# One order of steps for attention and experts, five gates spread by TensorE, and a router that replaces its largest values

**Profiler page.** The page is one execution under the profiler, slowest core; times in us unless marked ns, Lnnn a source line. Parts: engine busy times, 40 slices in busy tenths (PEclk is TensorE's granted clock), DMA queues, the critical chain, the costliest instruction groups (busy, mean ns, idle before and its releaser), DMA issues.

```text
span 176.3 us, 2380 instructions; the slowest of 8 cores (160.7 to 176.3 us)
## 1 busy us (share of the span) xinstructions
PE 135.1 (77%) x755; PEld 88.4 (50%) x755; DVE 95.3 (54%) x263; ACT 63.0 (36%) x123; POOL 89.9 (51%) x90
## 2 busy tenths in 40 slices
PE   5389296362765437939979499999999859999992
PEld 2156253251554215717735286666666536666640
DVE  0575988937699974788706042994233305222221
ACT  3055915822602557744324101232324211222211
POOL 8702500944994874925545370555522537555520
PEclk9999859855555555585899966999999999999999
DMA  5966642262600000000475524700199999970002
GB/s 139 258 192 175 159 128 83 80 137 44 243 1 2 4 1 5 0 0 13 56 155 137 137 99 130 242 0 0 10 70 141 140 157 156 152 197 0 0 4 60
DMA packets 11678, 16.33 MB, mean 93 GB/s; under 512 B 1130, under 2 KB 6250, under 8 KB 11538
## 3 DMA queue, kind: packets, MB, share of 16 engines
q1 hardware_dynamic: 11246, 15.40, 40.7%
q10 hardware_dynamic: 420, 0.79, 1.6%
HBM read 14.73 MB, written 1.38 MB: 91 GB/s over the span
## 4 chain that ended last, share of the span: by engine, by line
PE 46%; DVE 20%; DMA 14%; issue 11%; POOL 4%; ACT 3%; SPq 0%; DVEq 0%; POOLq 0%; ACTq 0%
PE bank L434 13%; PE bank L450 6%; PE bank L451 6%; PE bank L452 6%; DMA gate_b<-gate_scr 6%; DVE q_diag L842 5%; POOL gated_hid L983 4%; DMA ctx_s<-in_ctxT 4%; DMA q_diag<-maxT_s 3%; DVE row_max L861 3%; PE bank L507 2%; PE bank L524 2%; PE bank L472 2%; PE bank L466 2%; DVE neg_max L867 2%
## 5 line engine op out<-in xcount | busy, mean ns | idle before, releaser
L983 POOL TENSOR_TENSOR gated_hid<-probs_h,gate_b 128x512 f32<-128x512 f32 x32 | 40.6, 1278 | 41.6 <-DMA gate_b<-gate_scr 25.7
L908 DVE TENSOR_TENSOR probs_h<-probs_l,bank 128x512 f32<-128x512 f32 x32 | 22.0, 688 | 49.5 <-PE bank L452 31.7
L450 PE MATMUL bank<-x_h,w_h 128*128 128x512 f32 x68 | 41.8, 614 | 0.1
L434 PE MATMUL bank<-gated_hid,w_s 128*128 128x512 f32 x68 | 35.6, 613 | 6.2 <-POOL gated_hid L983 6.2
L682 ACT ACTIVATE probs_l<-bank 128x512 f32<-128x512 f32 x34 | 20.2, 595 | 54.6 <-DVE probs_h L908 33.2
L451 PE MATMUL bank<-x_h,w_l 128*128 128x512 f32 x68 | 28.4, 418 | 0.0
L452 PE MATMUL bank<-x_l,w_h 128*128 128x512 f32 x68 | 28.2, 415 | 0.0
L434 PEld LDWEIGHTS bank<-gated_hid,w_s 128*128 128x128 f32 x68 | 12.7, 192 | 12.2 <-POOL gated_hid L983 8.4
L967 POOL TENSOR_TENSOR probs_l<-probs,probs_h 128x512 f16<-128x512 f32 x16 | 18.5, 1176 | 0.4 <-ACT probs_h L654 0.3
L450 PEld LDWEIGHTS bank<-x_h,w_h 128*128 128x128 f32 x68 | 13.9, 204 | 9.3 <-DVE probs_h L908 4.3
L451 PEld LDWEIGHTS bank<-x_h,w_l 128*128 128x128 f32 x68 | 13.8, 203 | 8.9 <-issue 7.5
(11 more groups left out here) (110 smaller groups left out, 191.3 us busy)
## 6 DMA issues: line engine op xcount, KB each, us to landing
gate_b<-gate_scr SPq DMA_DIRECT2D x4, 1024.0 KB, 20.6
gate_b<-gate_scr SPq DMA_DIRECT2D x2, 1280.0 KB, 27.9
w_s<-in_w2T SPq DMA_DIRECT2D x1, 1088.0 KB, 6.3
gate_b<-gate_scr SPq DMA_DIRECT2D x2, 512.0 KB, 10.3
gate_b<-in_w1T SPq DMA_DIRECT2D x2, 320.0 KB, 5.7
gate_b<-in_w3T SPq DMA_DIRECT2D x2, 320.0 KB, 7.0
x_s<-in_x SPq DMA_DIRECT2D x2, 256.0 KB, 5.9
gate_b<-gate_scr SPq DMA_DIRECT2D x2, 256.0 KB, 6.9
```

The lines of the kernel that those rows point to most:

```text
L434: pe.matmul(bank[Y[c]][:, 0:CH], w2_s[:, w, :], gated_hid[f % GATED][:, :], start=(s == 0), stop=(s == STEPS - 1)).then_inc(w2_mm, 1)
L450: pe.matmul(dst[:, :], hi[:, w, :], x2_h[:, at], start=True, stop=False)
L908: dve.tensor_tensor(dst[:, :], silu[f % 2][:, :], bank[H3[f % 2]][:, :], ALU.mult).then_inc(f_hid, 1)
L983: pool.tensor_tensor(gated_hid[f % GATED][:, :], hid[f % 2][:, :], gate_b[:, e, :], ALU.mult).then_inc(f_gated, 1)
```

**Timings so far.**

| | us |
|---|---|
| time, median of 3 runs (lowest to highest) | 176.94 (176.49 to 178.5) |
| profiled execution, its own time | 178.09 |
| its span, slowest core (all cores 160.7 to 176.3) | 176.3 |
| TensorE busy | 135.1 (77%) |
| VectorE, ScalarE, GpSimd busy | 95.3, 63.0, 89.9 |

**Reference program.**

```python
def _L0_xattn_ref(q, k, v, mask, wq, bq, wk, bk, wv, bv):
    qp = q @ wq.T + bq
    kp = k @ wk.T + bk
    vp = v @ wv.T + bv
    ...
    scores = jnp.einsum('bhqd,bhkd->bhqk', qh, kh) / np.sqrt(Dh).astype(np.float32)
    scores = scores - 10000.0 * (1.0 - mask[:, None, None, :])
    attn = jax.nn.softmax(scores, axis=-1)
    out = jnp.einsum('bhqk,bhkd->bhqd', attn, vh)
    ...
def _L0_ffn_ref(hidden_states, gate_w, expert_bias, w1, w2, w3, sw1, sw2, sw3):
    ...
    router_logits = x @ gate_w.T
    biased = router_logits + expert_bias
    _, sel = lax.top_k(biased, TOP_K)
    raw = jnp.take_along_axis(router_logits, sel, axis=-1)
    rw = jax.nn.softmax(raw.astype(jnp.float32), axis=-1).astype(x.dtype)
    g = jnp.zeros((T, E), x.dtype).at[jnp.arange(T)[:, None], sel].add(rw)
    for e in range(E):
        routed = routed + g[:, e:e + 1] * _swiglu(x, w1[e], w2[e], w3[e])
    shared = _swiglu(x, sw1, sw2, sw3)
    out = (shared + routed).reshape(B, S, Hd)
    return out
x = x + jnp.tanh(g_xattn[0]) * _L0_xattn_ref(_layernorm(x, axis=-1), ctx_1024, ...)
x = x + jnp.tanh(g_ffn[0]) * _L0_ffn_ref(_layernorm(x, axis=-1), L0_ffn_gate_w, ...)
```

**Modification.** The list of steps is now written out as one list for attention and experts. The experts' two up-projections (`up1`, `up3`) and the down-projection (`down`) are steps of their own. The router marks the four largest values by replacing them, without indices. The first chunk's gates of experts 0 to 4 are spread to all partitions by a matmul with rows of ones and copied by ScalarE; the others still come by DMA. The banks for the up-projections are a ring of three in the first chunk and of four in the second; `silu` and `hid` have buffers of their own. ScalarE converts the first weights (`w_high` 0) before the first keys. Core of the diff:

```diff
-GATE_GROUPS = ((0, 1), (1, 3), (3, 7), (7, 11), (11, EXPERTS))
+GEXP_SILU = (False, True)
+GATE_GROUPS = ((0, 2), (2, 5), (5, 8), (8, 12), (12, EXPERTS))
+EARLY = 5
...
+ORDER = [
+    ("ln1_stats", 0), ("ln1_scale", 0), ("router", 0, 6), ("rows", 0), ("w_high", 0), ("k_fast", 0),
+    ("w_rest", 0), ("xT", 0), ("ln1_stats", 1), ("q_fast", 0), ("k_slow", 1), ("q_slow", 1), ("v", 0),
+    ("small", 0), ("w_high", 1), ("diag", 0), ("scores", 0), ("w_high", 2), ("w_rest", 1), ("q_rest", 1),
...
+    ("st", 4), ("pv", 2), ("st", 5), ("st", 6), ("st", 7), ("norm", 0), ("k_rest", 2), ("pv", 3), ("pv", 4),
+    ("norm", 1), ("pv", 5), ("norm", 2), ("pv", 6), ("k_stack", 2), ("q_stack", 2), ("w2_load", 0), ("pv", 7),
+    ("v", 2), ("norm", 3), ("ln2_stats", 0), ("ln2_stats", 1), ("v_sum", 2), ("ln2_scale", 0), ("w_rest", 2),
+    ("ln2_scale", 1), ("x2T", 0), ("x2T", 1), ("x2_rest", 0), ("v_split", 2), ("x2_rest", 1), ("logits", 0),
+    ("diag", 2), ("up1", 0), ("router", 0, 0), ("router", 0, 1), ("scores", 8), ("scores", 9),
+    ("router", 0, 2), ("router", 0, 3), ("router", 0, 4), ("router", 0, 5), ("max", 8), ("gexp", 0),
+    ("up1", 1), ("max", 9), ("router", 0, 7), ("up3", 0), ("scores", 10), ("scores", 11), ("w_high", 3),
+    ("w_rest", 3), ("max", 10), ("max", 11), ("up3", 1), ("gateT", 0), ("up1", 2), ("neg", 2), ("diag", 3),
+    ("up3", 2), ("spread", 0), ("spread", 1), ("up1", 3), ("spread", 2), ("max", 12), ("max", 13), ("up3", 3),
+    ("maxT", 2), ("scores", 12), ("scores", 13), ("up1", 4), ("spread", 3), ("scores", 14), ("scores", 15),
+    ("max", 14), ("max", 15), ("up3", 4), ("down", 0), ("st", 8), ("neg", 3), ("st", 9), ("down", 1),
+    ("maxT", 3), ("st", 10), ("down", 2), ("st", 11), ("pv", 8), ("pv", 9), ("norm", 4), ("st", 12),
+    ("st", 13), ("down", 3), ("pv", 10), ("pv", 11), ("norm", 5), ("st", 14), ("st", 15), ("up1", 5),
+    ("pv", 12), ("pv", 13), ("up1", 6), ("norm", 6), ("ln2_stats", 2), ("norm", 7), ("up3", 5), ("spread", 4),
...
-        H1, H3, Y, O, W, M = (0, 1), (2, 4), (3, 5), 4, (5, 6), 7
+        Y, O, W, M = (3, 5), 4, (5, 6), 7
+        H_RINGS = ((0, 1, 2), (0, 1, 2, 4))
+        ST_BANKS = ((0, 1), (6, 5))
...
+                        if n == 0 and group.stop <= EARLY:
+                            continue
...
+                if step == "spread":
+                    pe.wait_ge(g_s, 1)
+                    pe.wait_ge(c_rows, 1)
+                    pe.matmul(take(SPREAD_BANKS[n % 2], g_b, n + 1)[:, :], rows_of[:, n, :], gate2T[:, :],
+                              start=True, stop=True).then_inc(g_mm, 1)
...
+                if step == "spread":
+                    act.wait_ge(g_mm, n + 1)
+                    act.activation(gate_b[:, n, :], bank[SPREAD_BANKS[n % 2]][:, 0:CH], ACT.Copy).then_inc(g_b, 1)
...
-                        last = dve.max_index(top8_at[:, t, :], top8[:, t, :], biased[:, t, :])
-                    link(last)
-                    link(dve.tensor_copy(top_at[:, ts, :], top8_at[:, ts, :]))
-                elif part == 3:
-                    for j in range(TOP_K):
-                        last = dve.tensor_tensor(hit[:, j, ts, :], over_tokens(ids), over_experts(top_at[:, ts, j]),
-                                                 ALU.is_equal)
+                        last = dve.match_replace(left[:, t, :], top4[:, t, :], biased[:, t, :], -LARGEST)
                     link(last)
                 elif part == 4:
-                    link(dve.tensor_reduce(chosen[:, ts, :], hit[:, :, ts, :].rearrange("p j t e -> p t e j"),
-                                           AX_X, ALU.add))
-                    link(dve.tensor_scalar(masked[:, ts, :], chosen[:, ts, :], -1.0, NEVER, ALU.add, ALU.mult))
+                    link(dve.tensor_scalar(masked[:, ts, :], left[:, ts, 0:EXPERTS], -LARGEST, -1.0, ALU.is_equal, ALU.add))
```

More of the change, by code:

```diff
@@ L15 @@
 F16 = mybir.dt.float16
-U32 = mybir.dt.uint32
 ALU = mybir.AluOpType
@@ L41 @@
 GATED = 5
-GATE_GROUPS = ((0, 1), (1, 3), (3, 7), (7, 11), (11, EXPERTS))
+LAG = 3
+GEXP_SILU = (False, True)
+GATE_GROUPS = ((0, 2), (2, 5), (5, 8), (8, 12), (12, EXPERTS))
 WARM = 7
@@ L49 @@
 NEVER = 1e30
+LARGEST = float(np.finfo(np.float32).max)
+PADS = 8 - TOP_K
+EARLY = 5
 PIECES = ((0, 3), (3, 8), (8, 13), (13, STEPS))
@@ L56 @@
           "ids": EXPERTS, "gateT": EXPERTS, "wq": DIM, "wk": DIM, "bq": 1, "bk": 1}
[L59 to L88, removed]
@@ L91, in schedule @@
-def schedule():
[L93 to L119, removed]
@@ new lines @@
+ORDER = [
+    ("ln1_stats", 0), ("ln1_scale", 0), ("router", 0, 6), ("rows", 0), ("w_high", 0), ("k_fast", 0),
+    ("w_rest", 0), ("xT", 0), ("ln1_stats", 1), ("q_fast", 0), ("k_slow", 1), ("q_slow", 1), ("v", 0),
+    ("small", 0), ("w_high", 1), ("diag", 0), ("scores", 0), ("w_high", 2), ("w_rest", 1), ("q_rest", 1),
+    ("k_rest", 1), ("scores", 1), ("max", 0), ("v", 1), ("scores", 2), ("max", 1), ("scores", 3), ("max", 2),
+    ("max", 3), ("neg", 0), ("maxT", 0), ("v_sum", 0), ("q_stack", 1), ("ln1_scale", 1), ("k_stack", 1),
+    ("v_split", 0), ("v_sum", 1), ("xT", 1), ("diag", 1), ("st", 0), ("st", 1), ("q_slow", 2), ("scores", 4),
+    ("scores", 5), ("max", 4), ("scores", 6), ("max", 5), ("scores", 7), ("max", 6), ("st", 2), ("max", 7),
+    ("pv", 0), ("pv", 1), ("neg", 1), ("maxT", 1), ("q_rest", 2), ("v_split", 1), ("st", 3), ("k_slow", 2),
[4 rows of a table added]
+    ("diag", 2), ("up1", 0), ("router", 0, 0), ("router", 0, 1), ("scores", 8), ("scores", 9),
[5 more added lines that the diff above has]
+    ("max", 14), ("max", 15), ("up3", 4), ("down", 0), ("st", 8), ("neg", 3), ("st", 9), ("down", 1),
[5 rows of a table added]
+    ("x2_rest", 3), ("up3", 8), ("router", 1, 0), ("router", 1, 1), ("router", 1, 2), ("router", 1, 3),
+    ("router", 1, 4), ("up3", 9), ("logits", 1), ("up3", 10), ("up1", 10), ("down", 6), ("down", 7),
+    ("down", 8), ("router", 1, 5), ("gexp", 1), ("up1", 11), ("up1", 12), ("down", 9), ("router", 1, 6),
[5 rows of a table added]
+    ("up1", 26), ("up3", 26), ("up1", 27), ("down", 19), ("down", 20), ("down", 21), ("down", 22),
+    ("down", 23), ("down", 24), ("down", 25), ("down", 26), ("up3", 27), ("up1", 28), ("up3", 28), ("up1", 29),
+    ("up3", 29), ("up3", 30), ("up1", 30), ("up3", 31), ("up1", 31), ("up1", 32), ("up3", 32), ("down", 27),
+    ("down", 28), ("up1", 33), ("down", 29), ("y", 0), ("up3", 33), ("down", 30), ("down", 31), ("down", 32),
+    ("down", 33), ("out", 0), ("y", 1), ("out", 1),
+]
@@ L122, in after @@
+def schedule():
+    return ORDER
 def after(eng, sem, count):
@@ L189, in build @@
         x2_h, x2_l = sb("x2_h", [128, TOKENS], F32R), sb("x2_l", [128, TOKENS], F32R)
[L192 to L196, removed]
+        lg, masked, shifted, gexp = (sb(n, [128, TILES, EXPERTS]) for n in ("lg", "masked", "shifted", "gexp"))
+        biased, left = (sb(n, [128, TILES, EXPERTS + PADS]) for n in ("biased", "left"))
+        top8, top4 = (sb(n, [128, TILES, 8]) for n in ("top8", "top4"))
+        gate3 = sb("gate3", [128, TILES, 3, EXPERTS])
+        gate2T = sb("gate2T", [128, TOKENS // len(CHUNKS)], F32R)
+        pick, rows_of = sb("pick", [128, EXPERTS]), sb("rows_of", [128, EARLY, 128], F32R)
         top, gsum, ginv = (sb(n, [128, TILES]) for n in ("top", "gsum", "ginv"))
@@ L204, in build @@
         gated_hid = [sb(f"gated_hid{i}", [128, CH]) for i in range(GATED)]
-        silu, hid = ([m[:, 2 * i:2 * i + 2, :].rearrange("p r n -> p (r n)").bitcast(F32) for i in range(2)]
-                          for m in (probs_l, probs_h))
+        silu, hid = ([sb(f"{n}{i}", [128, CH]) for i in range(2)] for n in ("silu", "hid"))
         gate_b = sb("gate_b", [128, EXPERTS, CH])
@@ L216, in build, with st_bank, h_bank @@
         bank = [ctx.enter_context(nc.psum_tensor(f"bank{i}", [128, 512], F32)) for i in range(8)]
-        H1, H3, Y, O, W, M = (0, 1), (2, 4), (3, 5), 4, (5, 6), 7
+        Y, O, W, M = (3, 5), 4, (5, 6), 7
+        H_RINGS = ((0, 1, 2), (0, 1, 2, 4))
+        ST_BANKS = ((0, 1), (6, 5))
         K_BANKS = (0, 1, 2, 3)
         Q_BANKS = (4, 5, 6, 0)
+        QUERY_BANK = 2
         KEY_BANKS = (None, 7, 4)
-        V_BANKS = (3, 2, 2)
-        X2_BANKS = (2, 7, 5, 6)
-        OUT_BANKS = (6, 7)
+        V_BANKS = (3, 2, 6)
+        X2_BANKS = (2, 7, 7, 7)
+        SPREAD_BANKS = (6, 7)
+        OUT_BANKS = ((3, 6), (7, 0))
         def out_bank(t):
-            return Y[0] if t % 2 else O
+            return Y[0] if t % 2 and t < CHUNKS[0][1] * QTILES else O
+        def st_bank(n):
+            return ST_BANKS[n >= 2 * CHUNKS[0][1] * QTILES][n % 2]
+        def h_bank(f, which):
+            c, s = divmod(f, STEPS)
+            return H_RINGS[c][(2 * s + which) % len(H_RINGS[c])]
         d_pack_a, d_pack_b, d_mask, d_mask_scr, d_mask_k = (
@@ L237, in build @@
         d_gate = sems("d_gate", len(GATE_GROUPS))
-        c_tanh, c_mask, c_id16, c_gate, c_bv = (
```

(154 more changed lines are left out.)

**Effect.** The kernel now needs 4.4% more time.

The changed kernel took 184.95 us (median of 4 runs, 183.43 to 185.79) against 176.72 us (4 runs): a ratio of 1.0435, 95% interval 1.0336 to 1.0534. Ratios here are formed from the executions in the faster of two states that every kernel shows, medians from all executions, so a ratio is not exactly the quotient of two medians. The change is slower by 4.35%, on every core: spans of 177.8 to 183.3 us, against 160.7 to 176.3 us before.

A forecast was written before the change was run, and what follows sets the result against it. A chain of short dependent steps bounds the kernel to about 77 us, then TensorE bounds the experts. Starting 13 to 14 us earlier, less about 4 us, nets about 10 us: 176.9 to 167 us, range 159 to 177.

The forecast's parts named there:

- an earlier start of the experts: Before the experts' steady stretch: mask product, router and gate spreading together let it begin 13 to 14 us earlier.
- The start 5 us earlier: Attention: third quarter's mask product, taken as 4.79 us, moves behind first-half logits; normalised tokens' transposes start some 5 us earlier.
- The router shorter by 2 to 3 us: Router: dropping the index search and comparisons, one step of which took 1.65 us, saves an estimated 2 to 3 us.
- Six microseconds from spreading five gates by matmul: First five experts: five matmuls and copies replace the wait for a 9.99 us DMA broadcast, saving 6 us.
- Four microseconds lost: Second-half softmax between expert steps 4 and 5, three first-half banks, weights converted before first keys: about 4 us lost.
- The strongest way to the other side: ScalarE's start waits and second-half softmax each keep TensorE's clock near 0.59 ten microseconds more: about 181 us; slower: 0.15.

**Why the prediction was wrong.**

The forecast was 167 us: an earlier start of the experts, 13 to 14 us, less some 4 us lost in the new order. The kernel took 184.95 us, against 176.72 before.

- **Main cause.** The sum treated transfers as work off the path once five experts' gates no longer came by DMA. It did not ask what the other eleven gates' broadcasts would stand in front of. The new list issues them, 2,816 KB, right ahead of the 16 KB spread of the third quarter's maxima, and that spread took 23.00 us to land. TensorE waited 20.1 us for it, and for 18 of them every engine was idle. With the three broadcasts moved behind the maxima and nothing else changed, the kernel took 167.04 us, a ratio of 0.9555 (0.947 to 0.964) to the kernel before. With only the first of them left ahead, 768 KB, the spread took 9.11 us and the kernel 169.31. That settles the order of these transfers as the cause, not the new list as a whole.
- **The start 5 us earlier, by taking the third quarter's mask product (VectorE's, which builds the operand `q_diag`) out of the way.** Right in direction, too small, and a row was misread: the transposes of the normalised tokens began at 57.01 us instead of 67.75, so 10.7 us earlier. The product of 4.79 us that it counted is the fourth quarter's; the third's took 2.17 us. The new list puts both behind the transposes, and with them the scores and row maxima of both quarters, which the kernel before worked through between 45 and 64 us. How much each gave was not measured.
- **The router shorter by 2 to 3 us.** From its first sum to the transposes of the gates: 71.61 to 78.99 us before, 62.18 to 67.58 us after, so 7.4 and 5.4 us: 2.0 us, as forecast. But the third quarter's mask product (3.76 us) now lies on VectorE between the tokens and the router.
- **Six microseconds from spreading five gates by matmul.** From the transposes of the gates to the first product by them: 10.07 us before (78.99 to 89.06), 3.24 us after (67.58 to 70.82): 6.8 us. Near.
- **Four microseconds lost to the second half's softmax between the experts, three banks, and weights converted ahead of the first keys.** Roughly right in size: in the kernel with the broadcasts moved, the first product by gates is at 70.5 us and the span 163.6 us, so 93.1 us remain, against 87.2 us (89.1 to 176.3) before, 5.9 us more for the first two. The third, at the start, is not in these 5.9: the copy of the turned tokens came at 16.33 us instead of 12.27 in the changed kernel, and the gains above are net of that. With the broadcasts moved, taking the keys first again changed the time from 167.04 to 167.14 us, so no cost of this order shows in the time.
- **The strongest way to the other side.** It named waits and a slow clock around ScalarE and the softmax, at 181 us. The time was near by luck, as the mechanism was another: the softmax did hold TensorE, but because its maxima sat behind a transfer. The slow clock (0.50 from 90 to 100 us, and 2.00 us for a pair of matmuls that takes 0.86) came after the idle stretch and was not its cause; with the broadcasts moved the clock was 1.00 and 0.97 from 80 to 100 us.

The failing step is thus one missing term: a wait of 20 us that the new order makes TensorE spend on a transfer. The diff showed it: the step that turns the first chunk's gates now precedes the step that turns the third quarter's maxima, and SyncE walks the same list. The other terms were nearer, and their errors partly cancel: with the broadcasts moved the first product by gates is 18.6 us earlier instead of 13 to 14, 5.9 us are lost behind it instead of 4, the span is 12.7 us shorter in the profiled executions and the median 8.6 us. That this kernel's 167.04 us is the forecast almost to the digit is therefore in part luck.

**What to carry to other kernels.**

When a list of steps is reordered, walk it once for the DMA engines as well: write down, for each small transfer that an engine soon waits for, the bytes issued before it and not yet landed. Moving the urgent transfer to another queue bought 1.7% here, not clear of the noise, where it was still issued after the bulk; issuing the 2,816 KB after it instead of before it bought 8.8%. And a step put earlier in one list moves on every engine that walks it, the transfers too.

**What the runs showed of the hardware.**

A 16 KB transfer issued from ScalarE's queue, 1.5 us after the first of three broadcasts on SyncE's queue, moved no packet for 12 us and was waited for until 20 us after its issue, with the DMA share at 1.02 from 80 to 90 us; 3 to 8 us had been expected. On another core of the same execution it was issued 0.25 us before the first broadcast, and the wait for it ended 5.9 us after its issue. On SyncE's own queue such a transfer took 23.00 us behind 2,816 KB, 9.11 us behind 768 KB and 2.27 us with nothing ahead.
